# Gated cross-attention with experts: probabilities as the stationary operand, and the softmax shift partly as a bias

## What was changed

The product of probabilities and values is turned: the transposed probabilities of a head (128x128) are stationary and the 17 columns of `v_one` are streamed, four heads one after the other into 32-column places of a bank. The result has queries on the partitions, so the two copies and the two sets of four transposes of `ot` go, and VectorE normalises straight from the result of the product. The clearing of banks 6 and 7 goes too. In groups 1, 2, 4 and 5 VectorE writes the maximum times -0.25 and ScalarE takes it as the bias of four exponentials, one for each head, that read the scores from PSUM; in the other four groups the subtraction on VectorE stays. At the start, the transfer of the q weights is issued second, the load of the first expert's weights waits for the split of the q weights, the angles and their sine come later, and the splitting of the first experts' weights on GpSimd is spread over other rounds.

```diff
--- before.py
+++ after.py
@@ -282,9 +282,7 @@
         rsum = t("rsum", [P, HEADS])
         attn = t("attn", [P, HEADS, HD])
 
-        ot0, at_hi = twice(st, "ot0", "at_hi", [P, DC, P])
-        ot1, at_lo = twice(st, "ot1", "at_lo", [P, DC, P])
-        ot = (ot0, ot1)
+        at_hi, at_lo = t("at_hi", [P, DC, P], F32R), t("at_lo", [P, DC, P], F32R)
         proj = attn[:].rearrange("p h d -> p (h d)")
         x1 = t("x1", [P, D])
         stats2 = t("stats2", [P, 6])
@@ -343,8 +341,7 @@
         neg_half, vpos, newt = t("neg_half", [P, 1]), t("vpos", [P, 1]), t("newt", [P, 1])
         newton1, newton2 = sem("newton1"), sem("newton2")
         passed_v, passed_p, passed_sp = sem("passed_v"), sem("passed_p"), sem("passed_sp")
-        ot_done, half_read = [sem(f"ot_done{k}") for k in range(2)], sem("half_read")
-        ot_mm, psum_zeros = sem("ot_mm"), sem("psum_zeros")
+        half_read = sem("half_read")
         TAIL_STEPS, GATE_STEPS = 6, 7
         block = st.enter_context(nc.Block(no_gpsimd_drain=True))
 
@@ -354,6 +351,7 @@
 
 
         LOAD, PROJECT, ATTEND, TAIL, PLACE = range(5)
+        SHIFT_ON_ACT = (1, 2, 4, 5)
         DEPTH, PEELED = 5, 6
 
         def earlier(at, u, back):
@@ -363,6 +361,7 @@
         @block.sync
         def _(sp):
             sp.dma_start(x_sb[0][:], x[0]).then_inc(x_in[0], 16)
+            sp.dma_start(w_raw[:, 0:2048], wq).then_inc(w_in["q"], 16)
             sp.dma_start(const[:], cf).then_inc(small_in, 16)
             sp.dma_start(pos_in[:], pos).then_inc(small_in, 16)
             sp.dma_start(gate2[:], gates).then_inc(small_in, 16)
@@ -383,7 +382,7 @@
                         sp.dma_start(x_sb[j][:], x[b]).then_inc(x_in[j], 16)
                     sp.dma_start(c_raw[:], ctx_t[b]).then_inc(c_in, 16)
                     if isinstance(b, int) and b == 0:
-                        for name, w in (("q", wq), ("kv", wkv), ("o", wout)):
+                        for name, w in (("kv", wkv), ("o", wout)):
                             a, z = parts[name]
                             sp.dma_start(w_raw[:, a:z], w).then_inc(w_in[name], 16)
                 if at(TAIL):
@@ -419,7 +418,6 @@
                 g.memset(row[j][:], 0.0).then_inc(init_done, 1)
             g.memset(seen[:], 0.0).then_inc(init_done, 1)
             g.memset(slot_f[:], 0.0).then_inc(init_done, 1)
-            load_w(g, 0)
 
             def pairs(out_t, cos, sin, chain, done, b):
                 o = out_t[:].rearrange("p (a c) -> p a c", c=2)
@@ -460,11 +458,14 @@
 
             def early_weights(r):
 
-                if r in (1, 4):
-                    split_w1(pool, r // 3)
-                if r in (2, 5):
-                    split_w2(pool, r // 3)
-                    load_after_split(pool, r // 3 + 1)
+                if r == 0:
+                    pool.wait_ge(w_hi_done, 1)
+                    load_w(nc.gpsimd, 0)
+                if r in (2, 4):
+                    split_w1(pool, r // 4)
+                if r in (3, 5):
+                    split_w2(pool, r // 4)
+                    load_after_split(pool, r // 4 + 1)
 
             def one_round(at):
                 if at(PROJECT):
@@ -500,8 +501,6 @@
             a = nc.scalar
             act.wait_ge(small_in, 16 * 5)
             a.activation(tanh2[:], gate2[:], ACT.Tanh).then_inc(tanh_done, 1)
-            act.wait_ge(angles, 7)
-            a.activation(sincos[:], turn[:], ACT.Sin).then_inc(sincos_done, 1)
 
             def split_weights(name):
                 lo, hi = parts[name]
@@ -511,6 +510,8 @@
             def first_work(u):
 
                 if u == 0:
+                    act.wait_ge(angles, 7)
+                    a.activation(sincos[:], turn[:], ACT.Sin).then_inc(sincos_done, 1)
                     split_weights("kv")
                 if u == 1:
                     split_weights("o")
@@ -520,7 +521,14 @@
                 if at(ATTEND):
                     b = at(ATTEND)[0]
                     act.wait_ge(shifted, b * GROUPS + u + 1)
-                    a.activation(soft[u % 2][:], soft[u % 2][:], ACT.Exp, scale=SCALE).then_inc(exp_done, 1)
+                    if u in SHIFT_ON_ACT:
+                        need(act, prob_mm, b * GROUPS + u - 1)
+                        for h in range(4):
+                            last = a.activation(soft[u % 2][:, h, :], bank[2 + u % 2][:, h * P:(h + 1) * P], ACT.Exp,
+                                                bias=smax[u % 2][:, h:h + 1], scale=SCALE)
+                        last.then_inc(exp_done, 1)
+                    else:
+                        a.activation(soft[u % 2][:], soft[u % 2][:], ACT.Exp, scale=SCALE).then_inc(exp_done, 1)
                 of, v = earlier(at, u, 1)
                 if of:
                     b = of[0]
@@ -566,18 +574,6 @@
                             .then_inc(kt_done, 1)
                         a.activation(k_t[j][:, :, 1, :], k4, ACT.Copy, scale=const[:, C_ODD:C_ODD + 1])\
                             .then_inc(kt_done, 1)
-                    if at(ATTEND) and u == 5:
-                        b = at(ATTEND)[0]
-                        act.wait_ge(pv_mm, b * GROUPS + 4)
-                        need(act, o_mm, b)
-                        a.activation(ot[0][:].rearrange("p c n -> p (c n)"), bank[6][:], ACT.Copy)\
-                            .then_inc(ot_done[0], 1)
-                    if at(TAIL) and u == 1:
-                        b = at(TAIL)[0]
-                        act.wait_ge(pv_mm, (b + 1) * GROUPS)
-                        need(act, o_mm, b)
-                        a.activation(ot[1][:].rearrange("p c n -> p (c n)"), bank[7][:], ACT.Copy)\
-                            .then_inc(ot_done[1], 1)
                     if at(PROJECT) and isinstance(at(PROJECT)[0], int) and at(PROJECT)[0] == 0:
                         first_work(u)
                     if at(LOAD) and isinstance(at(LOAD)[0], int) and at(LOAD)[0] == 0 and u == 5:
@@ -631,7 +627,7 @@
                         pe.wait_ge(kt_done, 2 * (b + 1))
 
                     r = 32 * (u % 4)
-                    need(pe, shifted, b * GROUPS + u - 1)
+                    need(pe, exp_done if (u - 2) % GROUPS in SHIFT_ON_ACT else shifted, b * GROUPS + u - 1)
                     for c in range(2):
                         ch = 2 * (u // 4) + c
                         last = nc.tensor.matmul(bank[2 + u % 2][:, c * 2 * P:(c + 1) * 2 * P],
@@ -657,15 +653,14 @@
                     pe.wait_ge(prob_done, b * GROUPS + v + 1)
                     if v == 0:
                         need(pe, half_read, b)
-                        if isinstance(b, int) and b == 0:
-                            pe.wait_ge(psum_zeros, 2)
                     if v == 4:
                         need(pe, attn_done, b)
                     for i in range(4):
 
                         h = (2 * (v // 4) + i // 2) * 8 + (v % 4) * 2 + i % 2
-                        last = nc.tensor.matmul(bank[6 + v // 4][32 * i:32 * i + HD + 1, (v % 4) * P:(v % 4 + 1) * P],
-                                                v_one[j][:, h, :], soft_t[v % 2][:, i, :], start=True, stop=True)
+                        at_col = 32 * ((v % 4) * 4 + i)
+                        last = nc.tensor.matmul(bank[6 + v // 4][:, at_col:at_col + HD + 1],
+                                                soft_t[v % 2][:, i, :], v_one[j][:, h, :], start=True, stop=True)
                     last.then_inc(pv_mm, 1)
 
             def project(u, b, j, n):
@@ -700,12 +695,6 @@
                     three(bank[0][:], ct, kv_w, CC, lambda t, c: t[:, c, :], lambda w, c: w[:, c, D:2 * D])\
                         .then_inc(v_mm, 1)
 
-            def tail(u, b, j, n):
-                if u in (0, 2):
-
-                    pe.wait_ge(ot_done[u // 2], b + 1)
-                    four_transposes(bank[6 + u // 2], ot[u // 2][:].rearrange("p c n -> p (c n)")).then_inc(ot_mm, 1)
-
             def transpose_values(b, j, n):
                 pe.wait_ge(attn_done, b + 1)
                 need(pe, x2_lo_done, b)
@@ -753,15 +742,11 @@
                     scores(at, u)
                     if u in (2, 3):
                         probs(at, u)
-                    if at(TAIL) and u == 2:
-                        tail(u, *at(TAIL))
                     if at(PROJECT):
                         project(u, *at(PROJECT))
                     if u not in (2, 3):
                         probs(at, u)
                     if at(TAIL):
-                        if u == 0:
-                            tail(u, *at(TAIL))
                         if u == 7:
                             transpose_row(*at(TAIL))
                     if at(PLACE) and u == 1:
@@ -814,9 +799,8 @@
             def first_work(at, u):
 
                 if at(LOAD) and at(LOAD)[0] == 0:
-                    if u == 4:
+                    if u == 7:
                         first_angles()
-                    if u == 7:
                         split_weights(0, "q")
```

(9 more changed lines are left out.)

## What the kernel has to compute

```python
# attention, for each of 16 batches: 128 queries, 128 keys, 32 heads of 16
q = (layernorm(x) @ Wq).reshape(b, n, 32, 16)
k, v = split(ctx @ Wkv, 2)                       # ctx is 256 wide
q, k = apply_axial_rope(q, pos), apply_axial_rope(k, pos)
logits = einsum('bqhd,bkhd->bhqk', q, k) / 4
w = softmax(logits, axis=-1)
attn = einsum('bhqk,bkhd->bqhd', w, v)
x = x + tanh(g_xattn) * (attn.reshape(b, n, 512) @ Wout + bout)
# experts, on the layernorm of that x
probs = softmax(xf @ gate_w.T); routing_weights, selected = top_k(probs, 6)
moe_out = einsum('te,tei,ehi->th', combine, silu(gate) * up, w2)
x = x + tanh(g_ffn) * (moe_out + shared_out)
```

## Baseline

| what | value |
|---|---|
| time, median of 3 (lowest to highest) | 1578.87 us (1576.19 to 1580.75) |
| the profiled execution, its own time | 1579.53 us |
| its span | 1577.7 us |
| TensorE busy in the span | 1482.9 us (94%) |
| VectorE busy | 721.9 us (46%) |
| ScalarE busy | 495.8 us (31%) |
| GpSimd busy | 670.1 us (42%) |
| scores on TensorE (L637), 512 records | 148.9 us, 411 ns each |
| maximum on VectorE (L882), 128 | 87.7 us, 685 ns each |
| exponential on ScalarE (L523), 128 | 80.8 us, 631 ns each |
| chain that ended last, by engine | PE 78%, DVE 11%, issue 4%, ACT 3%, DMA 1% |

### Its profile

The page is one execution under the profiler, slowest core; times in us unless marked ns, Lnnn a source line. Parts: engine busy times, 40 slices in busy tenths (PEclk is TensorE's granted clock), DMA queues, the critical chain, the costliest instruction groups (busy, mean ns, idle before and its releaser), DMA issues.

```text
span 1577.7 us, 32053 instructions
## 1 busy us (share of the span) xinstructions
PE 1482.9 (94%) x8986; PEld 1260.8 (80%) x8987; DVE 721.9 (46%) x1523; ACT 495.8 (31%) x982; POOL 670.1 (42%) x1135
## 2 busy tenths in 40 slices
PE   3999999999999947999999999999999999999998
PEld 2566666666666636999999999999999999899997
DVE  3577777777767742222222222222222222255555
ACT  3344444444444412222222222222222222211111
POOL 4537644444434340457242444444444210634542
PEclk9799999999989857999999999999999999999998
DMA  4202332112311235332333333334332332345654
GB/s 172 82 31 72 129 114 98 71 71 85 128 71 61 87 125 193 136 128 82 130 135 136 136 136 130 135 129 136 136 136 81 129 131 80 116 149 178 217 186 136
DMA packets 76009, 190.01 MB, mean 120 GB/s; under 512 B 10451, under 2 KB 12500, under 8 KB 73268
## 3 DMA queue, kind: packets, MB, share of 16 engines
q1 hardware_dynamic: 54260, 99.28, 18.9%
q0 software_dynamic: 21696, 90.06, 16.3%
HBM read 116.80 MB, written 72.50 MB: 120 GB/s over the span
## 4 chain that ended last, share of the span: by engine, by line
PE 78%; DVE 11%; issue 4%; ACT 3%; DMA 1%; POOL 1%; SPq 0%; DVEq 0%; ACTq 0%; POOLq 0%
PE bank L1343 34%; PE bank L1377 18%; PE bank L612 11%; PE bank L637 4%; PE bank L1313 3%; DVE smax L882 3%; PE bank L1354 3%; PE bank L650 2%; DVE soft L885 2%; PE bank L619 1%; ACT soft_t L529 1%; PE bank L667 1%; DVE x L930 1%; DVE stats L933 1%; DMA w_raw<-in_wq 1%
## 5 line engine op out<-in xcount | busy, mean ns | idle before, releaser
L1343 PE MATMUL bank<-w_hi,x_hi 128*128 (+1 forms) x1144 | 290.1, 335 | 1.6 <-POOL w_lo L209 1.6
L1343 PE MATMUL bank<-w_hi,x_lo 128*128 (+1 forms) x1144 | 278.4, 324 | 0.0
L1343 PE MATMUL bank<-w_lo,x_hi 128*128 (+1 forms) x1144 | 278.2, 324 | 0.0
L205 POOL CAST w_hi<-w_raw 128x352 fp32r<-128x352 f32 x144 | 62.5, 482 | 451.1 <-PE bank L1343 451.1
L1433 DVE SCALAR_TENSOR_TENSOR act<-silu,row_w,bank 128x352 f32<-128x352 f32 x111 | 64.4, 580 | 321.4 <-ACT silu L1285 307.4
L1285 ACT ACTIVATE silu<-bank 128x352 f32<-128x352 f32 x143 | 66.4, 465 | 456.6 <-PE bank L1343 456.6
L1343 PEld LDWEIGHTS bank<-w_hi,x_lo 128*128 128x128 f32 x1144 | 200.7, 189 | 0.0
L1343 PEld LDWEIGHTS bank<-w_lo,x_hi 128*128 128x128 f32 x1144 | 200.6, 189 | 0.0
L1343 PEld LDWEIGHTS bank<-w_hi,x_hi 128*128 128x128 f32 x1144 | 193.7, 189 | 1.8 <-POOL w_lo L209 1.8
L1377 PE MATMUL bank<-w_hi,a_hi 128*128 (+3 forms) x429 | 172.1, 401 | 4.1 <-DVE a_lo L1421 3.7
L1377 PE MATMUL bank<-w_hi,a_lo 128*128 (+3 forms) x429 | 170.3, 397 | 0.0
(11 more groups left out here) (184 smaller groups left out, 2411.4 us busy)
## 6 DMA issues: line engine op xcount, KB each, us to landing
xr<-expert_rows SPq DMA_DIRECT2D x111, 264.0 KB, 2.7
y_rows<-y SPq DMA_DIRECT2D x111, 256.0 KB, 2.0
w_raw<-in_w POOLq DMA_DIRECT2D x18, 1408.0 KB, 6.7
w_raw<-in_w POOLq DMA_DIRECT2D x18, 512.0 KB, 8.0
x_sb<-in_x SPq DMA_DIRECT2D x16, 256.0 KB, 3.0
x_res<-in_x SPq DMA_DIRECT2D x16, 256.0 KB, 3.3
x_rows<-x SPq DMA_DIRECT2D x16, 256.0 KB, 4.0
x_rows<-row SPq DMA_DIRECT2D x16, 256.0 KB, 4.0
```

Source lines behind the costliest of these rows:

```text
L1343: last = nc.tensor.matmul(to[:, 0:WIDTH], xx[jt][:, d, :], w[d][half][:, cols], start=(d == 0 and xx is x_hi and w is w1_hi), stop=(d == D ...
```

## Expected

The prediction took TensorE to bound the attention stage. It summed 1578.9 + 52 (product less transposes) - 13 (filled gaps) - 6 (start), with 0 for the bias form, to 1612 us, range 1585 to 1634.

## Measured

Run time went up by 8.0%.

The changed kernel takes 1708.11 us (median of 9 executions, 1688.38 to 1715.0) against 1579.42 us (median of 10, 1574.97 to 1581.43): 1.0797 times as long, with a 95% interval of 1.0763 to 1.0832. It is slower by 129 us. The ratios and intervals in this document are worked out from fast executions alone, so this one isn't quite the quotient of the two medians, 1.0815.

The account below looks back on a forecast made before the run.

Parts of the forecast that it names:

- Which engine sets the pace: Attention stage: TensorE sets the pace, busy 93.94 us of 100; VectorE (73.23) and ScalarE (44.02) have room on average.
- The price of the turned product: Product of probabilities and values, attention stage: 0.88 us a group instead of 0.34 us, adding 4.3 us a batch.
- The transposes and gaps: Attention stage: removed transposes save 1.1 us a batch, leaving net 52 us for 16; filled TensorE gaps take off 13 us.
- The bias form: Four attention groups: VectorE loses a 0.69 us subtraction, ScalarE gets four smaller exponentials for one of 0.63 us; counted 0.
- The start: Start of the kernel: first weights, landing after 11.04 us, should land earlier when asked for first; 6 us gained.

## Afterwards

### Why the prediction saw the direction and missed the size

**The main cause.** The change made the kernel 129 us slower (1579 to 1708 us) above all because TensorE's granted clock fell in the attention stage, from 0.97 to 0.77 in the stretch from 100 to 500 us, while TensorE was busy for 398 of those 400 us. What made it fall is that the turned product streams 17 columns behind each load of a 128x128 operand. With the same loads and up to 96 columns streamed the clock there was 0.96 and the kernel took 1602 us: 106 of the 129 us, or 83%, came back with the columns. The kernel with everything else of the change but the old product took 1577 us.

The size of that part can be estimated. The two levels of the clock (1.2 and 2.4 GHz) make the share of time at the lower one twice what the mean lacks to 1: before, 2 x 0.038 of 1577.7 us, 120 us; after, 2 x 0.112 of 1707.1 us, 382 us; with 96 columns, 2 x 0.043 of 1602.1 us, 138 us. Between the last two, 244 us more at the lower level cost 105 us, 0.43 us for each. By that, the 262 us that the change added over the kernel before cost 113 us. The single instructions agree: at the lower level a group of the turned product took 1.66 us instead of about 0.92 us, ahead of the scores in both cases, and a 512-column matmul 0.42 us instead of 0.23 us, so that a microsecond there does 0.55 us of work and loses 0.45 us. The remaining 16 us of the 129 are, by this estimate, what the change costs in TensorE's own time less what it gives. The kernel with up to 48 columns bears this out: 0.057 x 2 of 1620.0 us is 185 us, 47 us above the kernel with 96 columns, worth 20 us at that price, and it took 18 us longer.

**Which engine sets the pace: right.** The prediction said that TensorE bounds the attention stage. After the change the chain of waits lies on TensorE for 91% of the span instead of 78%. With the old product issued twice TensorE had about 29 us more to do and the kernel took only 7 us longer, so before the change TensorE still had gaps to fill (20.6 us of the 400 from 100 to 500 us); it was the limit, but not fully.

**The price of the turned product: right.** It was read as 0.88 us for a group, from float32 products of a 128x128 operand with 16 columns at 0.11 us a record. It measured 0.81 to 0.98 us at full clock, in the median 0.89 us, where the old product took 0.34 us. The Trainium skill says, in "TensorE: Matmul & The Clock Gate", section "LDWEIGHTS (loading the stationary operand)", that a load takes the number of its columns divided by 1.2 in ns, whatever the rows; for 128 columns that gives an estimate of 107 ns. The trace agrees at full clock, with its 0.11 us from record to record; at the lower level a record took 0.2 us (1.66 us for eight), and there the measurement decides. The form with 96 columns shows from another side that the load sets the price: behind the same load, 96 columns instead of 17 changed the median from 0.89 to 0.92 us.

**The transposes and gaps: right in kind, too large in the sum.** The prediction summed product, transposes, filled gaps and start to plus 33 us. The share of the loss that isn't the clock's is estimated above as 16 us. The kernel with 96 columns, whose clock (0.957) is nearly that of before (0.962), measured 23 us over the kernel before. In it TensorE was busy for 46 us more (1529.3 instead of 1482.9 us), where the prediction counted 52 us for product less transposes; some 8 of the 46 are the clock's by the price above. It was idle for 22 us less, where the prediction counted 13 us of filled gaps and 6 us at the start.

**The bias form: right.** It was counted as 0. The kernel with the bias form and the new start but the old product took 0.9989 times the kernel before (0.9974 to 1.0003), and the turned product without the bias form took 1703 us against 1708 us with it. The four exponentials of a group cost ScalarE 4 x 368 ns against 631 ns, but before them it waited 198 us for VectorE, and only 1% of the chain of waits lay on it.

**The start: smaller.** The prediction counted 6 us; the first projection starts 3.8 us earlier (16.87 instead of 20.68 us). The wait for the weights ended, but ScalarE then waited for the last small transfer, whose 5.38 us took the weights' place in the chain, and VectorE did the angles after that. How much of the 3.8 us reached the end isn't shown: with the new start, the bias form and the old product the kernel was 2 us faster than before, which can't be told from nothing.

**The step that failed: the clock was left out of the sum.** Every price was taken from rows at full clock (356 to 362 us, where it was 1.00) and multiplied by 16 batches, as if the change couldn't touch the clock. That term stood at nothing, and by the estimate above it is some 113 us of the 129: the clock from 100 to 500 us went from 0.97 to 0.77. There were signs in the profile before, small ones. In the first 80 us the clock was 0.83, and from 100 to 500 us, with its many short products, it was 0.97, where the expert stage, with mostly 352 and 512 columns for each load, ran at 1.00 from 800 to 1200 us with TensorE busy for all of it. A change that adds short products should have had a term for it and a wider range to the slow side.

The Trainium skill says on that same page, in the section "The HAM clock gate (the "warmup" mystery)", that the lower clock is the resting state, and that a monitor of how busy the array has been releases it. The runs agree that activity raises the clock: more columns streamed took it from 0.888 over 0.943 to 0.957. They add that "busy" in the profile is not that activity: at 398 of 400 us busy, the clock was 0.77. What counts as activity is not shown by these runs; they show that streamed columns move the clock and that loads with 17 columns behind them did not hold it up.

**What stays open.** Whether other engines or the transfers have a part in when the clock falls was not tried. Why more columns changed nothing in the first 100 us (a clock of 0.80 with 17, 48 and 96 of them), and why 48 and 96 differed only after 500 us (0.75 and 0.85), is not known. Nor was it tried what the turned product would need to be faster than the old one; in all three widths it was slower than before.

### What to carry to other kernels

Before swapping which operand is stationary, price the record by its load and ask also what it streams: a product that loads 128 columns and streams 17 costs 0.11 us a record at full clock and can slow everything around it by taking TensorE's clock down. Read the granted clock of each stage before the change, and where it isn't at 1.00 although TensorE is nearly always busy, count a change that thins the streams as a risk for the whole stage. If a load-bound product must stay, streaming more columns behind the same load can be a gain even if nobody reads them (1708 us with 17, 1619 us with 48, 1602 us with 96).

### What the runs showed of the hardware that was not expected

- TensorE without a gap isn't TensorE at full clock: busy for 398.45 of 400 us, clock 0.77, and in one stretch of 8 us busy for all of it at 0.57.
- Useless streamed columns made the kernel 106 us faster, at 0.03 us more for a group at full clock (medians 0.92 and 0.89 us).
- Adding about 29 us of wide-stream work to TensorE cost 7 us and did not lower the clock (0.99 against 0.97 from 100 to 500 us).
- Load-bound products slow at the lower level as streaming ones do: a group of the turned product took 1.66 us instead of about 0.92 us, a 512-column matmul 0.42 us instead of 0.23 us. The price of 0.43 us for each us at the lower level fits that.
